# Row mixing by 32x32 blocks on sixteen array tiles, with rearranged output partitions, four stores per group and a new order on TensorE

## What was changed

The rows of a group are dealt out so that a mixing matrix is block diagonal in 32x32 blocks at fixed places. `mix_rows` becomes sixteen matmuls of 32 by 32 with 512 columns, one on each array tile (row tile r, column tile q, written to accumulator r), in place of four of 128 by 128. An accumulator's partitions then hold rows in another order, so the 1 MB store of a group becomes four stores of 256 KB, one for each 32 partitions. To make the tokens' order fit, the transposes of the load stage and of `turn` write their output in a permuted order, and the layout of the per-token coefficients changes: `coefficients_to_rows` has 16 small matmuls in place of four, with one more for the offsets, and VectorE has two more operations per half behind them. GpSimd builds blocks of 32 elements per partition in place of 128. The order on TensorE within a group is now `pre_mix(n+2)`, `mix_rows(n)`, `post(n)`, `turn(n+2)`, `branch(n+1)`; on ScalarE the eviction of x_pre moves ahead of the four evictions of the mixed rows, and the eviction of the branch moves behind the store.

```diff
-                        mix_blk[:, h, q, :, :], bcast(token_mask.unsqueeze(2), [P, TPR, 4]),
-                        bcast(ms[:, q, bass.ds(n, 1), 0:4], [P, TPR, 4]),
+                        mix_blk[:, h, q, :, :], bcast(block_mask.unsqueeze(2), [P, TB, 4]),
+                        bcast(ms[:, q, bass.ds(n, 1), 0:4], [P, TB, 4]),
...
+            dealt = [t[:, :].rearrange("p (j r q t) -> p q r t j", j=STREAMS, r=Q, q=Q) for t in tp]
...
-                        mm = PE.transpose(tp[k][:, q * P:(q + 1) * P],
-                                          xh[:, (n % GH) * Q + q, k * P:(k + 1) * P], ident)
+                        mm = PE.transpose(dealt[k][:, q], xh[:, (n % GH) * Q + q, k * P:(k + 1) * P], ident)
...
             def coefficients_to_rows(half):
                 pe.wait_ge(s["hs"], half + 1)
+                PE.matmul(off_ps, sel, hoff[:, :, :, :].rearrange("p r g i -> p (r g i)"),
+                          start=True, stop=True).then_inc(s["off_full"], 1)
                 for q in range(Q):
                     pe.wait_ge(s["rp_free"], half * Q + q + 1)
-                    part = slice(q * TPR, (q + 1) * TPR)
-                    PE.matmul(rp[:, :], sel[part, :], hs[part, :, :, :].rearrange("p g i j -> p (g i j)"),
-                              start=True, stop=True).then_inc(s["rp_full"], 1)
+                    for r in range(Q):
+                        part = slice(r * TPR, (r + 1) * TPR)
+                        mm = PE.matmul(rp[part, :], sel[part, q * TPR:(q + 1) * TPR],
+                                       hs[part, :, :, :].rearrange("p g i j -> p (g i j)"), start=True, stop=True)
+                    mm.then_inc(s["rp_full"], 1)
...
-                        mm = PE.transpose(turned[:, k * GT:(k + 1) * GT], xp_sb[:, k * P:(k + 1) * P], ident)
+                        mm = PE.transpose(turned[:, k * GT:(k + 1) * GT].rearrange("p (r q t) -> p q r t", r=Q, q=Q),
+                                          xp_sb[:, k * P:(k + 1) * P], ident)
...
-                def mix_rows(n, q):
-                    rows, r = slot_rows(n)
-                    if q == 0:
-                        pe.wait_ge(s["mix_blk"], n * Q + Q)
-                    pe.wait_ge(s["o_out"], n * Q + q + 1)
-                    mm = PE.matmul(op[q][:, :], mix_blk[:, n % 2, q, :, :].rearrange("p t i -> p (t i)"),
-                                   rows[:, r + q, :], start=True, stop=False)
-                    if q == Q - 1:
-                        mm.then_inc(s["rows_read"], 1)
+                def mix_rows(n):
+                    rows, slot = slot_rows(n)
+                    pe.wait_ge(s["mix_blk"], n * Q + Q)
+                    pe.wait_ge(s["o_out"], n * Q + Q)
+                    for q in range(Q):
+                        for r in range(Q):
+                            part = slice(r * TPR, (r + 1) * TPR)
+                            mm = PE.matmul(op[r][q * TPR:(q + 1) * TPR, :],
+                                           mix_blk[part, n % 2, q, :, :].rearrange("p t i -> p (t i)"),
+                                           rows[part, slot + q, :], start=True, stop=False)
+                    mm.then_inc(s["rows_read"], 1)
...
                 turn(begin)
                 pre_mix(begin + 1)
+                turn(begin + 1)
                 branch(begin)
                 for n in range(begin, end):
-                    mix_rows(n, 0)
-                    mix_rows(n, 1)
-                    if n + 1 < end:
-                        turn(n + 1)
-                    mix_rows(n, 2)
-                    mix_rows(n, 3)
+                    if n + 2 < end:
+                        pre_mix(n + 2)
+                    mix_rows(n)
+                    post(n)
+                    if n + 2 < end:
+                        turn(n + 2)
                     if n + 1 < end:
                         branch(n + 1)
-                    post(n)
-                    if n + 2 < end:
-                        pre_mix(n + 2)
...
-                                 tp[k][:, :].rearrange("p (n j) -> p j n", j=STREAMS),
+                                 tp[k][:, :].rearrange("p (j n) -> p j n", j=STREAMS),
...
-                branched(n + 1, 1)
 
             def mixed(n, h, left=2):
 
-                act.wait_ge(s["stored"][h], (n // 2 + 1) * 16)
+                if left >= 2:
+                    pre_mixed(n + 2)
+                act.wait_ge(s["stored"][h], (n // 2) * 16 * Q + 16)
+                for r in range(Q):
+                    act.wait_ge(s["o_full"], EIGHT + n * Q + r + 1)
+                    A.activation(mixed_rows[:, h * Q + r, :], op[r][:, :], ACT.Identity,
+                                 bias=ms_off[:, r, bass.ds(n, 1)]).then_inc(s["o_out"], 1)
+                act.wait_ge(s["o_out"], FOUR + n * Q + Q)
+                out = dst[bass.ts(n, Q * P), :].rearrange("(q r p) c -> q p r c", q=Q, r=Q)
                 for q in range(Q):
-                    if q == 2 and left >= 2:
-                        pre_mixed(n + 2)
-                    act.wait_ge(s["o_full"], EIGHT + n * Q + q + 1)
-                    A.activation(mixed_rows[:, h * Q + q, :], op[q][:, :], ACT.Identity,
-                                 bias=ms[:, q, bass.ds(n, 1), OFFSET]).then_inc(s["o_out"], 1)
-                act.wait_ge(s["o_out"], FOUR + n * Q + Q)
-                act.dma_start(rows_of(dst, n), mixed_rows[:, h * Q:(h + 1) * Q, :]).then_inc(s["stored"][h], 16)
+                    act.dma_start(out[q], mixed_rows[q * TPR:(q + 1) * TPR, h * Q:(h + 1) * Q, :]
+                                  ).then_inc(s["stored"][h], 16)
+                if left >= 1:
+                    branched(n + 1, 1 - h)
                 if left >= 2:
                     pre_turned(n + 2)
-                    branched(n + 2, h)
```

More of the change, by code:

```diff
@@ L45 @@
 NLP = 32
-SETS, PRE, OFFSET_SET = 6, 4, 5
-OFFSET = slice(5, 6)
+SETS, PRE = 5, 4
+TB = TPR // Q
 T = 512
@@ L57 @@
 ABSORB_STEPS = 12 * ITERS_PER_ABSORB - 3
-STEPS = 28 + ABSORB_STEPS * ABSORBS
+STEPS = 30 + ABSORB_STEPS * ABSORBS
 STAT_STEPS = 21
@@ L70 @@
 C_FIRST = C_LOCAL + TPR
-C_LANE = C_FIRST + TPR
+C_DEAL = C_FIRST + TPR
+C_BLOCK = C_DEAL + 7 * TB
+C_QUAD = C_BLOCK + TB
+C_LANE = C_QUAD + Q
 C_COLS = C_LANE + P // 2
@@ L343, in ffn_program @@
         first_mask = const[:, C_FIRST:C_FIRST + TPR]
+        deal_mask = const[:, C_DEAL:C_DEAL + 7 * TB]
+        block_mask = const[:, C_BLOCK:C_BLOCK + TB]
+        quad_mask = const[:, C_QUAD:C_QUAD + Q]
         xh = m.sb("xh", [P, GH * Q, W])
@@ L365, in ffn_program @@
         hs = m.sb("hs", [P, GH, SETS, 4])
+        off = m.sb("off", [P, GH, 4])
+        hoff = m.sb("hoff", [P, Q, GH, 4])
+        shift_own = m.sb("shift_own", [P, HALVES * GH])
+        shift_quad = m.sb("shift_quad", [P, Q, HALVES * GH])
         h_post = m.sb("h_post", [P, HALVES * GH, 4])
@@ L368, in ffn_program @@
         ms = m.sb("ms", [P, Q, HALVES * GH, SETS])
-        mix_blk = m.sb("mix_blk", [P, 2, Q, TPR, 4])
+        ms_off = m.sb("ms_off", [P, Q, HALVES * GH])
+        mix_blk = m.sb("mix_blk", [P, 2, Q, TB, 4])
         pre_blk = m.sb("pre_blk", [P, 2, Q, TPR])
@@ L382, in ffn_program @@
         w_sum_ps = turned[:, 0:NLP]
+        off_ps = turned[:, 0:Q * GH * 4]
+        shift_ps = turned[:, 0:HALVES * GH]
         tokens_ps = rp[:, 0:4 * HALVES * GH]
@@ L528, in _ @@
             for q in range(Q):
-                mm = PE.matmul(tokens_ps[q * TPR:(q + 1) * TPR, :].rearrange("p (k g) -> p k g", k=4), first_mask,
-                               m.row[:, :, q::Q], start=True, stop=True)
+                PE.matmul(shift_ps[q * TPR:(q + 1) * TPR, :], first_mask, m.row[:, 1, q::Q], start=True, stop=True)
+            for q in range(Q):
+                for r in range(Q):
+                    part = slice(r * TPR, (r + 1) * TPR)
+                    mm = PE.matmul(tokens_ps[part, :].rearrange("p (k g) -> p k g", k=4),
+                                   deal_mask[part, (3 - q) * TB:(3 - q) * TB + TPR], m.row[part, :, q::Q],
+                                   start=(q == 0), stop=(q == Q - 1))
             mm.then_inc(s["tokens"], 1)
@@ L583, in post @@
                     pe.wait_ge(s["y_in"], ONE + n + 1)
-                    for q in range(Q):
-                        part = slice(q * TPR, (q + 1) * TPR)
-                        PE.matmul(op[q][:, :], post_blk[part, n % 2, :, :].rearrange("p t i -> p (t i)"),
+                    for r in range(Q):
+                        part = slice(r * TPR, (r + 1) * TPR)
+                        PE.matmul(op[r][:, :], post_blk[part, n % 2, :, :].rearrange("p t i -> p (t i)"),
                                   y_sb[part, n % 2, :], start=False, stop=True).then_inc(s["o_full"], 1)
@@ L671, in pre_mixed @@
                 A.activation(xp_sb[:, :], xp[:, :], ACT.Identity,
-                             bias=tokens[:, 1, bass.ds(n, 1)]).then_inc(s["xp_in"], 1)
+                             bias=shift_own[:, bass.ds(n, 1)]).then_inc(s["xp_in"], 1)
```

(30 more changed lines are left out.)

## What the kernel has to compute

```python
x_norm = x * jax.lax.rsqrt(jnp.mean(x * x, axis=-1, keepdims=True) + RMS_EPS)
H_res = sinkhorn_log((x_norm @ W_res.T).reshape(B, T, 4, 4) + H_res_base)   # 50 iterations
H_pre = softmax(x_norm @ W_pre.T + H_pre_base)
H_post = softmax(x_norm @ W_post.T + H_post_base)
H_res = (1.0 - g) * I + g * H_res
x_streams = x.reshape(B, T, 4, 512)
x_pre = einsum('btnc,btn->btc', x_streams, H_pre)
y = x_pre @ W_branch
x_mixed = einsum('btij,btjc->btic', H_res, x_streams)
y_distributed = einsum('btc,btn->btnc', y, H_post)
# the model:
x = x + 0.5 * ffn(layernorm(x))
x = x + attn(layernorm(x))
x = x + 0.5 * ffn(layernorm(x))
```

## Where the time went without the edit

| | |
|---|---|
| time, median of 3 runs | 4234.81 us (4228.33 to 4241.08) |
| the profiled execution's own time | 4227.74 us |
| its span in the profile | 4225.9 us |
| TensorE matmul busy | 3529.3 us (84%) |
| VectorE busy | 3476.6 us (82%) |
| ScalarE busy | 2510.4 us (59%) |
| GpSimd busy | 2712.1 us (64%) |
| DMA | 382.44 MB, mean 91 GB/s |
| the `mix_rows` matmuls on rows loaded again (half 0), 256 instructions | 126.1 us |
| the `branch` matmuls, 512 instructions | 234.9 us |
| the evictions of the mixed rows, 256 instructions | 161.7 us |

### Profiler output for the unedited kernel

One profiled execution on the slowest core, in us unless ns is written; L12 is line 12 of the kernel. 1 busy time (PEld: TensorE's weight loads), 2 busy tenths in 40 slices (PEclk: granted clock), 3 DMA queues, 4 the chain that ended last, 5 costly groups with the idle time before them and its releaser, 6 DMA issues. The chain is left out here.

```text
span 4225.9 us, 97521 instructions
## 1 busy us (share of the span) xinstructions
PE 3529.3 (84%) x31216; PEld 2573.2 (61%) x31216; DVE 3476.6 (82%) x5515; ACT 2510.4 (59%) x4962; POOL 2712.1 (64%) x2449
## 2 busy tenths in 40 slices
PE   9039985959998999998999998999999999813999
PEld 7013333537777777777777777777777777701333
DVE  7879207129999999999999999999999999787930
ACT  6014346847776776776776776777677666611444
POOL 0002110029998999999999998999999999000221
PEclk9569997979999999999999999999999999955999
DMA  9106239652212212212212211211221111910623
GB/s 329 45 30 201 98 121 361 244 110 65 56 38 62 59 39 61 59 39 50 69 39 51 59 49 40 69 50 39 64 61 39 39 39 31 310 66 20 202 97 120
DMA packets 359308, 382.44 MB, mean 91 GB/s; under 512 B 77709, under 2 KB 209421, under 8 KB 358541
## 3 DMA queue, kind: packets, MB, share of 16 engines
q1 hardware_dynamic: 240078, 240.87, 20.0%
q10 hardware_dynamic: 118784, 135.80, 9.2%
HBM read 240.84 MB, written 135.79 MB: 89 GB/s over the span
## 5 line engine op out<-in xcount | busy, mean ns | idle before, releaser
L1388 POOL TENSOR_TENSOR scan_ch<-scan_hs,scan_c_bc 128x512 f32<-128x512 f32 x2048 | 2533.0, 1282 | 284.0 <-DMA scan_c_bc<-projected 151.9
L1349 DVE TENSOR_TENSOR_SCAN scan_hs<-scan_decay,scan_h_last,scan_bx 128x512 f32<-128x512 f32 x2048 | 2437.0, 1257 | 28.9 <-ACT scan_decay L1215 17.8
L1215 ACT ACTIVATE scan_decay<-scan_neg_dt,scan_a_pos 128x512 f32<-128x512 f32 x2048 | 1393.9, 711 | 5.7 <-DVE scan_hs L1349 5.6
L1430 PE MATMUL scan_bx<-scan_b_diag,scan_u_time 64*128 64x128 f32 x16384 | 1199.9, 286 | 195.1 <-DVE scan_hs L1349 188.2
L1430 PEld LDWEIGHTS scan_bx<-scan_b_diag,scan_u_time 64*128 64x128 f32 x16384 | 1004.0, 189 | 395.6 <-DVE scan_hs L1349 318.3
L1449 PE MATMUL scan_acc<-scan_ident,scan_ch 128*128 128x128 f32 x8192 | 1192.0, 282 | 6.5 <-POOL scan_ch L1388 3.1
L1449 PEld LDWEIGHTS scan_acc<-scan_ident,scan_ch 128*128 128x128 f32 x8192 | 884.8, 141 | 249.2 <-POOL scan_ch L1388 77.9
L448 POOL TENSOR_TENSOR ffn_pre_blk<-ffn_const,ffn_ms 128x128 f32<-128x128 f32 x64 | 27.0, 425 | 772.8 <-PE ffn_xp L551 413.0
L538 PE MATMUL ffn_rp<-ffn_hs,ffn_const 32*128 32x384 f32 x32 | 20.5, 730 | 301.8 <-DVEq L861 292.7
L1185 ACT ACTIVATE scan_ln1p<-scan_work 128x512 f32<-128x512 f32 x128 | 76.7, 599 | 311.1 <-PE scan_work L1407 311.1
L566 PE MATMUL ffn_yp<-ffn_wb,ffn_xpT 128*128 128x512 f32 x512 | 234.9, 602 | 0.0
(11 more groups left out here) (162 smaller groups left out, 3552.3 us busy)
## 6 DMA issues: line engine op xcount, KB each, us to landing
ffn_xh<-x_dram SPq DMA_DIRECT2D x32, 1024.0 KB, 5.9
x<-ffn_mixed_rows ACTq DMA_DIRECT2D x32, 1024.0 KB, 4.4
project_xh<-x SPq DMA_DIRECT2D x32, 1024.0 KB, 7.6
normed<-project_xT ACTq DMA_DIRECT2D x8, 4096.0 KB, 15.2
scan_xn<-normed SPq DMA_DIRECT2D x128, 256.0 KB, 4.1
scan_x_blk<-x SPq DMA_DIRECT2D x128, 256.0 KB, 3.5
scan_c_bc<-projected SPq DMA_DIRECT2D x32, 1024.0 KB, 10.0
x<-scan_o_sb ACTq DMA_DIRECT2D x128, 256.0 KB, 4.0
```

The costliest lines, as they stand in the source:

```text
L1215: A.activation(decay[:, n % RSLOTS, :], neg_dt[:, j % 2, :], ACT.Exp, scale=a_pos[:, j % DT, n:n + 1]).then_inc(s["decay"], 1)
L1349: V.tensor_tensor_scan(hs[:, n % HSLOTS, :], decay[:, n % RSLOTS, :], bx[n // 2 % 2][:, n % 2::2], h_last[:, j % DT, n:n + 1], ALU.mult, A ...
L1388: POOL.tensor_tensor(ch[:, n % GSLOTS, :], hs[:, n % HSLOTS, :], c_bc[:, par, n, :], ALU.mult).then_inc(s["scaled"], 1)
L1430: mm = PE.matmul(bx[p % 2][:, first:first + P], u_time[rows, j % 2, a, :], b_diag[rows, par, p, a, :, :].rearrange("p t e -> p (t e)"), st ...
```

## On the chip

The kernel now needs 1.5% less time.

The changed kernel takes 4170.57 us (median, 4160.55 to 4179.88), against 4232.85 us for the kernel before in the same comparison: a ratio of 0.9847, 95% interval 0.9831 to 0.9863. That is some 62 us less by the medians, 65 us by the ratio. The profiled execution has a span of 4166.0 us, 59.9 us under the span before.

A forecast was written before the change was run, and what follows sets the result against it. TensorE was taken to bound half 1 and VectorE half 0. Per FFN block, gains of 35, 6 and 4 us less about 3 us gave 42 us, 84 us for both: 4151 us, range 4122 to 4188 us.

The forecast's parts named there:

- The main cause is the one forecast: Row mixing in half 1, where TensorE sets the pace: small tiles take 2.2 us less per group.
- Sixteen tiles were expected to overlap as four do: Row mixing on TensorE: sixteen tiles run side by side, 1.2 us; at half the overlap, time near 4185 us.
- an estimate of 1.2: Forecast time in us of mix_rows per group on TensorE, with one more change of tiling.
- ScalarE has room for three more store issues: ScalarE, 44% busy even with the Sinkhorn functions, was to take three more store issues per group.
- the forecast 7.35 us: Forecast time of one group of half 1, 2.2 us less than before.
- where 35 was forecast: Half 1 in each FFN block: 16 groups at 2.2 us less each, a gain of 35 us.
- Half 0 was forecast to gain 10 us per block: Half 0, waiting for VectorE: seven Sinkhorn rounds gain 6 us, the last two groups 4 us.
- forecast: 20.2 to 19.4: Sinkhorn round beside mixing in half 0, from 20.2 us, limited by VectorE: a gain of 0.8 us per round.
- the last two groups, which were to gain 4 us: End of half 0: the two groups that no Sinkhorn round follows gain 4 us per block.
- the 3 us per block that was forecast: Cost of the longer coefficient step, about 3 us per FFN block.
- The rival by which the time would have ended higher: Load stage, TensorE 88% busy: strided transposes twice as long, 109 us more, 4260 us; chance of any slower result 0.06.

## Afterwards

### Why the prediction was right in direction and too high in size

Forecast was a gain of 84 us, to 4151 us with a range of 4122 to 4188. Measured were 62 us by the medians, to 4170.57 us, inside the range. Half 0 below is the first 16 groups of an FFN block, mixed beside VectorE's Sinkhorn rounds; half 1 is the other 16, mixed with VectorE at rest.

**The main cause is the one forecast.** Row mixing on sixteen 32x32 tiles takes 1.1 us of TensorE's time per group where four 128x128 matmuls took 3.63 us (in the new order), and in half 1, where TensorE set the pace, a group fell from 9.58 to 7.49 us. Half 1 became 27.4 and 30.2 us shorter in the two FFN blocks, 57.6 of the 59.9 us between the two profiles. The runs isolate it. With the new order but the 128x128 matmuls the kernel took 4225.18 us, only 0.2% less than before. The new order with the tiles and one store (which leaves the rows in another order in memory) took 4134.23 us, and with the four stores issued from SyncE 4140.30 us. The tiles, with the layout that they need, are thus worth 85 to 91 us in that order, and the four issues on ScalarE take 30 to 36 us of this back.

**Sixteen tiles were expected to overlap as four do: right.** The forecast took it from post and pre_mix, where four tiles finish eight instructions in about a microsecond. The 32 instructions of the sixteen tiles kept post waiting for 1.09 us (4073.32 to 4074.41 us in the kernel with one store), against an estimate of 1.2. The Trainium skill says the same: in "TensorEngine Tiling (Array Packing)", section "Key Properties", different tiles can load weights and multiply in parallel; this case's traces agree, with 32 instructions in 1.09 us where eight whole-array ones take 3.63 us. One reading in the forecast's sum was off: it gave pre_mix 1.01 us where its rows show 1.04 (4107.48 to 4108.52), so that 3.95 us of a group were left for row mixing and the transposes and not 3.98; nothing hangs on that.

**"ScalarE has room for three more store issues": this step failed.** It was judged by a busy share of 44%, which leaves the issuing of DMAs out, and the three further issues were put at nothing. Four issues of 256 KB held ScalarE for 2.88 and 3.57 us in the two groups shown, where the one issue of a 1 MB store takes 0.38 us, and they lie between the last eviction of one group and the eviction of the branch, for which the next post waits. On the timeline ScalarE's next work starts after "3.10 <-issue". With a single store issue a group takes 7.17 us, below the forecast 7.35 us, half 1 is 39.7 and 36.6 us shorter than before where 35 was forecast, and the time is 4134.23 us. With the four issues moved to SyncE it is 4140.30 us. The issues on ScalarE therefore cost some 30 us, more than the whole gap to the forecast. In the Trainium skill, "DMA: Bandwidth & Descriptors", section "Rules for kernel authors", spreading DMAs over several issuing engines saves only the sequencer's issue time. Here that time was on the path, and moving it saved 30 us.

**The new order was no side matter, at least with the four issues on ScalarE.** The forecast counted only the work that the tiles remove. With the tiles and the old order the kernel took 4450.11 us, 5.2% slower than before. A row mixing that needs all four accumulators free can't follow post closely: it waited 2.26 us for the evictions, the branch 0.91 to 1.70 us for its input, and the granted clock had a mean of 0.75 in 150 us of half 1. In half 0 VectorE waited 49.0 us for ScalarE's Ln, against 7.8 us before. No run had the tiles in the old order with a single store, so how much of the 5.2% is the order's own is not shown. The new order puts turn, branch and pre_mix, over 4.9 us of work, between post and the next row mixing.

**Half 0 was forecast to gain 10 us per block and gained 9.9 and 11.7, but not in the way that was forecast.** In block 2 the rounds beside mixing fell from 20.4 to 19.2 us (forecast: 20.2 to 19.4), close to the 18.9 us of a round without mixing. But the last two groups, which were to gain 4 us, lost: from the Ln of the last round to the first pre_mix of half 1 it was 14.9 us before (4045.2 to 4060.1) and is 21.3 us now (4009.1 to 4030.4). With a single store it was 15.1 us and with the stores from SyncE 17.5, so the issues on ScalarE are in it; but the order alone, with one store, had 20.6 us, and what the rest of the cause is stays open. What made up for the loss was not forecast: the stretch from the last round without mixing to the first with it, from one Ln to the next, went from 63.0 to 53.1 us, and the order alone took it to 55.4 us. Of half 0's gain the order alone made 6.3 and 7.9 us.

**Outside the mixing more was lost than the 3 us per block that was forecast.** Start to first mixing took 4.0 and 8.3 us longer. In the four profiles with the new layout it was 279.9 to 283.2 us in the first block and 282.6 to 286.4 in the second; with the old layout, in two profiles, 278.6 and 279.4, and 278.1 and 280.9. So some 3 to 5 us per block go with the layout. Projection and scan, which nothing touched, took 2967.0 to 2974.0 us over the six profiles, and the profile after has the highest of them: these 7 us are the spread of runs.

**The rival by which the time would have ended higher, strided transposes in the load stage at twice the time, did not occur.** The transposes of the load stage have the same median as before:

```profile
L493 PE MATMUL ffn_op<-ffn_const,ffn_xh x512: 272/273/454, 13.8 to 3703.6; 128*128 128x128 f32 x171
```

```profile
L508 PE MATMUL ffn_op<-ffn_const,ffn_xh x512: 272/273/454, 13.7 to 3682.7; 128*128 128x128 f32 x171
```

The first is the kernel before, the second the changed one, with minimum, median and maximum in ns. Their pace is the same too: from the first of sixteen to the first of the next sixteen it is 1.78 us, before (29.96 to 31.74 us) and after (31.23 to 33.01 us). Writing the output with a stride of 128 elements cost nothing here.

### What to carry to other kernels

When a block-diagonal matrix fills the array with zeros, independent small tiles give most of that time back, but count what the next engine does for each group in elapsed time, DMA issues included: a busy share of 44% said nothing of the 2.9 us of issuing. A split store belongs on a queue whose engine nobody waits for. And when a stage of a pipelined loop gets much shorter, the order has to be built anew around the waits that its length used to hide: with four issues on ScalarE, the same tiles were 5.2% slower than before in the old order and 1.5% faster in the new one.

### What the hardware showed that was not expected

The issue of a DMA does not have one price. One 1 MB store took ScalarE 0.38 us; of the four 256 KB stores an issue took a median of 0.46 us but up to 2.1 us (minimum, median and maximum in ns in the first line, the changed kernel; the second is the kernel with one store):

```profile
L727 ACTq DMA_DIRECT2D out_dram<-ffn_mixed_rows x128: 322/456/2097, 3879.6 to 4161.0; - x128
```

```profile
L725 ACTq DMA_DIRECT2D out_dram<-ffn_mixed_rows x32: 378/378/401, 3863.9 to 4133.1; - x32
```

Stores of 32 partitions also keep the DMA engines busier for the same bytes. In half 1, first the changed kernel, then the one with a single store, then the one with four stores from SyncE (busy us of PE, PEld, DVE, ACT, POOL; clock, DMA share, GB/s):

```profile
4050.00:4100.00 50.00, 48.30 (x395) 17.64 (x380) 0.00 (x0) 28.36 (x49) 10.80 (x41) 1.00 0.58 139
```

```profile
4050.00:4100.00 50.00, 50.00 (x421) 17.70 (x420) 0.00 (x0) 29.35 (x49) 11.21 (x42) 1.00 0.39 148
```

```profile
4050.00:4100.00 50.00, 50.00 (x424) 17.84 (x420) 0.00 (x0) 29.37 (x49) 11.22 (x42) 1.00 0.62 146
```

At 139 to 148 GB/s the share is 0.58 and 0.62 with four stores and 0.39 with one. It cost little here: 4140.30 us with four stores from SyncE against 4134.23 us with one store. Why the same bytes keep them busier was not tried, nor why some issues take several times as long as others.
